# Routing tables for two expert tiles from seven of eight batches, and another order of work ahead of the experts

### Which function is being tuned?

```python
h = layernorm(x) * (1 + ca) + sa
w = exp(tanh(einsum('bsd,btd->bst', h @ W + b, h) * lw)) * off_diag
x = x + ga * (w / (w.sum(-1, keepdims=True) + EPS)) @ h
h = layernorm(x) * (1 + cb) + sb
xf = h.reshape(T, D)
top_vals, top_idx = top_k(xf @ Wg, 2)
top_w = softmax(top_vals)
combine = zeros((T, E)).at[arange(T)[:, None], top_idx].add(top_w)
hid = relu(einsum('td,edf->tef', xf, W1) + b1)
sparse = einsum('te,tef,efd->td', combine, hid, W2) + combine @ b2
shared = relu(xf @ Ws1 + bs1) @ Ws2 + bs2
x = x + gb * (sparse + shared).reshape(B, S, D)
```

### Which lines change?

Two large tiles get their table entries from the counts of seven batches (`early_ranks`, `early_counts`, `early_tiles`) and lead the expert tiles; the remaining large tiles are made from what is left. The order of tiles is large, large, small, small, then large and small in turn. The last batch's sends have a semaphore of their own, and only tiles from the third on wait for it. The last 36 sends stand in one row on GpSimd, with no paced waits. ScalarE copies each front tile's output from PSUM into `h2_t`, in the place of the tile's input, and VectorE adds it to the result later: two tiles before the experts, the other six among the expert tiles. PE, ScalarE and VectorE have another order ahead of the experts.

```diff
+KIND = [0] * FIRST_LARGE + [1] * (SMALL_TILES - LARGE_TILES + FIRST_LARGE) + [1, 0] * (LARGE_TILES - FIRST_LARGE)
...
@@ SyncE
+            sp.wait_ge(early_table_ready, 1)
+            for j in range(FIRST_LARGE):
+                load_weights(j)
+            for par in range(2):
+                sp.wait_ge(scattered[par], 16 * 2 * G * (B // 2 - par))
+            for j in range(FIRST_LARGE):
+                load_rows(j)
             sp.wait_ge(counted, 1)
...
             sp.wait_ge(table_ready, 1)
+            for j in range(FIRST_LARGE, RING):
+                load_weights(j)
             sp.wait_ge(padded, 16 * (E + 1))
+            sp.wait_ge(last_scattered, 16 * 2 * G)
+            load_rows(FIRST_LARGE)
...
@@ GpSimd
+            for _ in range(2 * G - 3 * (G - FIRST) + G // 2):
+                send_next()
             rstd_2(B - 1)
...
-            pool.wait_ge(hidden_ready, 5)
...
-            pool.wait_ge(hidden_ready, 9)
...
-            pool.wait_ge(hidden_ready, 12)
...
+            for _ in range(2 * G - G // 2 + 2 * G):
+                send_next()
...
@@ ScalarE
+            def front_copy(n):
+                act.wait_ge(down_ready, n + 1)
+                nc.scalar.activation(front_y[n], yacc[n % 2], ACT.Copy).then_inc(y_evac, 1)
...
+            split_x(3, 1, shared_rows(3))
+            front_copy(0)
+            relu(2, w_shared, 0)
+            split_x(4, 0, shared_rows(4))
+            front_copy(1)
+            relu(3, w_shared, 1)
             stage_h2t(B - 1, 0)
             stage_h2t(B - 1, 1, xt_ps)
...
@@ VectorE
             count_chosen(B - 2, route_chain[B - 2])
             split_w(0, 0, w_shared)
+            split_x(0, 0, shared_rows(0))
+            split_x(1, 1, shared_rows(1))
             attend(B - 1)
-            split_x(0, 0, shared_rows(0))
+            take_ranks(B - 2)
+            assign(B - 2)
             scale_attended(B - 1)
-            take_ranks(B - 2)
+            split_x(2, 0, shared_rows(2))
             add_attended(B - 1)
-            assign(B - 2)
-            split_x(1, 1, shared_rows(1))
-            split_x(2, 0, shared_rows(2))
-            shared(0)
             moments_2(B - 1)
+            split_x(3, 1, shared_rows(3))
+            early_counts()
             normalise_2(B - 1, last_xhat)
+            split_x(4, 0, shared_rows(4))
             last_rows()
             route_chain[B - 1] = choose(B - 1)
             count_chosen(B - 1, route_chain[B - 1])
+            split_x(5, 1, shared_rows(5))
             take_ranks(B - 1)
-            split_x(3, 1, shared_rows(3))
             assign(B - 1)
...
+            split_x(6, 0, shared_rows(6))
+            early_tiles()
             total_counts()
+            split_x(7, 1, shared_rows(7))
             large_tiles()
...
             small_tiles()
             small_table()
...
+            add_shared_front(0)
+            add_shared_front(1)
...
+            for j in range(2, ROW_TILES - 3):
+                expert(j)
+                large = place_of(j)
+                if rows_of(j) == TILE and large <= FRONT - 2:
+                    add_shared_front(large + 1)
...
@@ PE
             values(B - 1, 1, G - 2)
+            ranks(B - 2)
             values(B - 1, 1, G - 1)
-            ranks(B - 2)
+            shared_up(0)
+            shared_up(1)
             pe.wait_ge(value_used, B)
-            shared_up(0)
             shared_down(0)
-            shared_up(1)
+            early_ranks()
             shared_up(2)
-            pe.wait_ge(rank_used, B - 1)
+            shared_down(1)
+            shared_up(3)
+            pe.wait_ge(early_counted, 1)
             transpose_h2(B - 1, 0, misc, last_xhat)
             transpose_h2(B - 1, 1, xt_ps, last_xhat)
+            shared_down(2)
             gate_logits(B - 1)
-            shared_down(1)
-            ranks(B - 1)
-            shared_down(2)
-            shared_up(3)
-            total_ranks()
             shared_up(4)
             shared_down(3)
+            ranks(B - 1)
             shared_up(5)
+            total_ranks()
             shared_down(4)
...
             shared_down(6)
             pe.wait_ge(counted, 1)
...
+            transpose_rows(0)
             shared_down(FRONT - 1)
+            transpose_rows(1)
+            expert_up(0)
+            expert_up(1)
+            expert_down(0)
+            transpose_rows(2)
+            expert_down(1)
```

More of the change, by code:

```diff
@@ L68, with place_of, rows_of, slot_of @@
 assert LARGE_TILES * TILE <= 2 * T - E * (TILE - 1) + TILE - 1
[L69 to L80, removed]
-def sent_in_all(par):
[L84 to L94, removed]
+assert FIRST_LARGE * TILE <= 2 * (T - S) - E * (TILE - 1) + TILE - 1
+KIND = [0] * FIRST_LARGE + [1] * (SMALL_TILES - LARGE_TILES + FIRST_LARGE) + [1, 0] * (LARGE_TILES - FIRST_LARGE)
+assert len(KIND) == ROW_TILES and sum(KIND) == SMALL_TILES and KIND[-4:] == [1, 0, 1, 0]
+def place_of(j):
+    return sum(k == KIND[j] for k in KIND[:j])
+def rows_of(j):
+    return SMALL if KIND[j] else TILE
+def slot_of(j):
+    return 2 * (place_of(j) % RING) + KIND[j]
+def slot_before(j):
+    return max([i for i in range(j) if slot_of(i) == slot_of(j)], default=None)
+def loads(j):
+    return 16 * (place_of(j) // RING + 1)
+def weight_loads(j):
+    return 16 * (j // SLOTS + 1)
+def sent_before(j):
+    return sum(16 * rows_of(i) // P for i in range(j) if i % RING == j % RING)
+def sent_in_all(par):
+    return sum(16 * rows_of(i) // P for i in range(ROW_TILES) if i % RING == par)
 class Chain:
@@ L169, in adaln_moe @@
         w_exp = [w_ring[:, i * PACK:(i + 1) * PACK] for i in range(RING)]
-        w_exp += [rows_all[:, i * PACK:(i + 1) * PACK] for i in range(CYCLE - RING)]
+        w_exp += [rows_all[:, i * PACK:(i + 1) * PACK] for i in range(SLOTS - RING)]
         normal = [a.rearrange("p (g d) -> p g d", g=G) for a in
@@ L211, in adaln_moe @@
         count = sb("count", [P, E])
+        early_count = sb("early_count", [P, E])
+        taken = sb("taken", [P, E])
+        left = sb("left", [P, E])
+        left_at = sb("left_at", [P, E])
         rest = sb("rest", [P, E])
@@ L214, in adaln_moe @@
         tiles_i = sb("tiles_i", [P, E], I32)
-        sums = sb("sums", [P, 2, 4, E // 2 + E])
+        sums = sb("sums", [P, 3, 4, E // 2 + E])
         row_at = sb("row_at", [P, E + 1])
@@ L234, in adaln_moe @@
             tile_x.append(small_rows[i].rearrange("p (k r) -> p k r", r=ROW))
-        tags = [sb(f"tags{i}", [P, rows_of(i) // P, 2]) for i in range(CYCLE)]
+        tags = [sb(f"tags{i}", [P, K, 2]) for i in range(SLOTS)]
         xt_hi, xt_lo = ([h_hi[par][:, i * TILE:(i + 1) * TILE] for par in range(2)] for i in range(2))
@@ L240, in adaln_moe @@
         last_lo, last_hi = halves_of_q[0:EARLY], halves_of_q[EARLY]
+        front_y = [h2_t[:, n * TILE:(n + 1) * TILE] for n in range(FRONT)]
         hidden = [work[:, i * C * TILE:(i + 1) * C * TILE].rearrange("p (c n) -> p c n", c=C) for i in range(RING)]
@@ L339, in adaln_moe @@
         padded = sem("padded")
-        x_loaded = [sem(f"x_loaded{i}") for i in range(CYCLE)]
-        w_loaded = [sem(f"w_loaded{i}") for i in range(CYCLE)]
+        x_loaded = [sem(f"x_loaded{i}") for i in range(SLOTS)]
+        w_loaded = [sem(f"w_loaded{i}") for i in range(SLOTS)]
         xt_ps_ready = sem("xt_ps_ready")
@@ L478, in _, with load @@
[L478 to L482, removed]
+            sp.wait_ge(last_scattered, 16 * 2 * G)
+            load_rows(FIRST_LARGE)
+            def load(j):
+                before_it = slot_before(j)
+                if before_it is not None:
+                    sp.wait_ge(xt_ps_ready, before_it + 1)
+                    sp.wait_ge(tagged, before_it + 1)
+                load_rows(j)
+                if j >= SLOTS:
+                    sp.wait_ge(y_evac, FRONT + j - SLOTS + 1)
+                load_weights(j)
@@ L485, in _ @@
+            for j in range(FIRST_LARGE + 1, ROW_TILES):
+                load(j)
             for par in range(RING):
@@ L802, in send @@
                     steps = [None, (down_ready, n + 2)]
-                wait_alone(pool, (y_ready, CYCLE * i + pos + 1))
-                for k in range(rows_of(pos) // P):
+                pool.wait_ge(y_ready, j + 1)
+                for k in range(rows_of(j) // P):
                     if paced and steps[k]:
[L806 to L816, removed]
+                        pool.wait_ge(*steps[k])
+                    send_rows(j, k)
+            for j in range(ROW_TILES - 1):
+                send(j, paced=(j < ROW_TILES - 3))
             for k in range(TILE // P):
@@ L1034, in expert_x, with expert_w @@
-            def expert_x(i, pos):
-                act.wait_ge(xt_ps_ready, CYCLE * i + pos + 1)
-                split_x(FRONT + CYCLE * i + pos, pos % 2, xt_ps[:, 0:rows_of(pos)])
-            def expert_relu(i, pos):
-                relu(FRONT + CYCLE * i + pos, w_exp[pos], pos % RING, rows_of(pos))
-            def expert(i, pos):
```

(229 more changed lines are left out.)

201 lines of the change are left out of this document (62 added, 139 removed).

### Where does the old version spend its time?

The page is one execution under the profiler, slowest core; times in us unless marked ns, Lnnn a source line. Parts: engine busy times, 40 slices in busy tenths (PEclk is TensorE's granted clock), DMA queues, the critical chain, the costliest instruction groups (busy, mean ns, idle before and its releaser), DMA issues.

```text
span 646.5 us, 12495 instructions
## 1 busy us (share of the span) xinstructions
PE 612.0 (95%) x4304; PEld 559.0 (86%) x4304; DVE 455.7 (70%) x1416; ACT 399.4 (62%) x637; POOL 339.3 (52%) x342
## 2 busy tenths in 40 slices
PE   4998999999999998987999999999999999999996
PEld 3787888898989897886998999999999999999996
DVE  6869797889898989886785664555445554453778
ACT  3786787878787876544346465565655657565441
POOL 3542605766666666677560475565655555566000
PEclk9998999999999999977999999999999999999999
DMA  7340000111111111111166456656566665611882
GB/s 259 138 162 2 1 1 19 34 34 34 35 34 34 34 39 34 41 43 44 62 201 202 129 184 210 190 179 194 188 208 193 200 190 185 197 54 30 333 338 114
DMA packets 32158, 77.67 MB, mean 120 GB/s; under 512 B 7198, under 2 KB 13630, under 8 KB 31968
## 3 DMA queue, kind: packets, MB, share of 16 engines
q1 hardware_dynamic: 22736, 59.48, 27.8%
q0 software_dynamic: 8640, 16.93, 7.8%
q10 hardware_dynamic: 720, 0.47, 0.2%
HBM read 54.52 MB, written 23.25 MB: 120 GB/s over the span
## 4 chain that ended last, share of the span: by engine, by line
PE 50%; DVE 3%; ACT 0%; issue 0%; DVEq 0%; ACTq 0%
PE value L1981 19%; PE misc L1981 7%; PE score L1771 7%; PE score L1773 7%; PE score L1772 7%; PE value L2032 2%; PE misc L1812 1%; PE value L2071 1%; DVE res L1681 0%; DVE res L1691 0%; DVE rows_all L1185 0%; DVE rows_all L1680 0%; DVE rows_all L1679 0%; DVE rows_all L1677 0%; DVE w_ring L1690 0%
## 5 line engine op out<-in xcount | busy, mean ns | idle before, releaser
L808 POOL DMA_INDIRECT rows_z<-tile_y,tags x138 | 139.2, 1009 | 115.0 <-DVE tile_y L1590 49.6
L1771 PE MATMUL score<-h_hi,h_lo 128*128 128x512 f32 (+1 forms) x252 | 94.5, 375 | 1.9 <-DVE h_hi L1299 1.8
L1799 PE MATMUL value<-w_ring,work 128*128 128x129 f32 x768 | 94.0, 280 | 1.0 <-ACT work L866 0.9
L1799 PEld LDWEIGHTS value<-w_ring,work 128*128 128x128 f32 x768 | 92.0, 196 | 3.3 <-ACT work L866 1.3
L1773 PE MATMUL score<-h_hi,h_lo 128*128 128x512 f32 (+1 forms) x252 | 89.1, 353 | 0.0
L992 ACT ACTIVATE work<-score,w_ring 128x512 f32<-128x512 f32 (+1 forms) x96 | 53.1, 615 | 57.5 <-PE score L1773 56.0
L612 POOL DMA_INDIRECT rows_x<-work,slot x64 | 65.3, 1021 | 40.0 <-issue 15.5
L864 ACT ACTIVATE work<-work 128x1024 f32<-128x1024 f32 x64 | 67.2, 1050 | 30.5 <-DVE work L1195 30.3
L1772 PE MATMUL score<-h_hi,h_lo 128*128 128x512 f32 (+1 forms) x228 | 79.6, 349 | 0.0
L1195 DVE TENSOR_TENSOR work<-score,lw 128x1024 f32<-128x1024 f32 x64 | 76.5, 1215 | 3.5 <-PE score L1773 3.1
L992 ACT ACTIVATE work<-score,w_shared 128x512 f32<-128x512 f32 x64 | 40.3, 684 | 52.3 <-PE score L1773 51.0
(11 more groups left out here) (264 smaller groups left out, 1282.9 us busy)
## 6 DMA issues: line engine op xcount, KB each, us to landing
w_ring<-packs SPq DMA_DIRECT2D x24, 578.0 KB, 3.8
rows_all<-packs SPq DMA_DIRECT2D x23, 578.0 KB, 4.0
lw<-rows_x SPq DMA_DIRECT2D x24, 260.0 KB, 3.8
res<-x SPq DMA_DIRECT2D x7, 512.0 KB, 7.7
h_t<-rows_z SPq DMA_DIRECT2D x3, 1024.0 KB, 11.4
mod<-mod_rows SPq DMA_DIRECT2D x1, 2560.0 KB, 8.7
rows_z<-tile_y,tags POOLq DMA_INDIRECT x142
rows_all<-rows_z SPq DMA_DIRECT2D x2, 1024.0 KB, 13.2
```

Of the source, the lines that this page charges most:

```text
L808: nc.gpsimd.indirect_dma_start(rows_z[:, :], bass.IndirectOffsetOnAxis(ap=tags[pos][:, k, 0:1].bitcast(I32), axis=0), tile_y[par][:, k, :] ...
L1771: nc.tensor.matmul(out, a_lo, b_hi, start=True, stop=False)
L1799: ins = nc.tensor.matmul(value[:, s // 3, c0:c0 + D + 1], prob[:, t % 4, s * P:(s + 1) * P], normal[b % 3][:, t, :], start=(t == 0 and s % ...
```

### How long did it take before?

| what | value |
|---|---|
| time, median of 3 runs | 648.47 us (648.4 to 648.59) |
| the profiled execution, and its span | 648.19 us, 646.5 us |
| TensorE (PE) busy | 612.0 us, 95% |
| VectorE (DVE) busy | 455.7 us, 70% |
| ScalarE (ACT) busy | 399.4 us, 62% |
| GpSimd (POOL) busy | 339.3 us, 52% |
| PE busy from 400 to 500 us | 100.00 us |
| DVE busy from 400 to 500 us | 50.87 us |

### Did it help?

The edit saved 1.5% of the run time.

The kernel takes 638.38 us (median of 8 runs, 636.76 to 639.74) against 648.4 us before (median of 8 runs): a ratio of 0.9845, 95% interval 0.9834 to 0.9856, so 10.0 us less. The profiled execution's span is 636.4 us against 646.5 us.

The account below looks back on a forecast made before the run. TensorE was taken to set the time almost everywhere. Four waits (7.05 us) plus clock (4.7 us) gave 11.7 us; less about 1 us for ranks and 1 us for tables, 9.7 us gained: 639.0 us, between 635.5 and 645.5.

Parts of the forecast that it names:

- The wait of 3.37 us ahead of the last batch's transposes: TensorE's wait on the last batch's normalisation before the experts; a down and an up product (3.74 + 2.75 us) would cover it.
- the 0.87 us ahead of the gate logits: TensorE's wait between the last batch's transposes and the gate logits; a down product put there would cover it.
- The clock: After the longest wait the granted clock is 0.50; without idle it should stay up, gaining 1.8 + 2.9 = 4.7 us.
- The first wait of 1.85 us, ahead of the first shared up product: TensorE's wait on VectorE's split after the last attention values; splitting two tiles before the attention sum would cover its 1.85 us.
- about 1 us for the ranks: Deduction of about 1 us because the ranks now wait for the prefix sums ahead of the last values.
- 1 us off for VectorE's longer table work: Deduction of 1 us from the 11.7 us gain, for VectorE's longer work on the tables.
- The wait of 0.96 us at an expert transpose: TensorE's wait ahead of an expert transpose, 0.96 us, counted in the 7.05 us sum of four waits.
- The way to a slower kernel: Third tile's rows arrive late, TensorE idles some 8 us, clock falls in the expert stage: 652 us; chance of slower 0.08.

### Why the prediction came out so close, and where a step was off

Forecast were 639.0 us (the terms add up to 9.7 us, which from 648.47 us would be 638.8); measured were 638.38 us, 10.0 us less than the kernel before. The main cause was named: time in which TensorE idled, or ran at half clock behind an idle, between the last attention values and the first expert tile. That stretch took 73.16 us before and 63.10 us after. TensorE's idle time in it fell from 6.16 to 1.93 us, and its busy time from 67.00 to 61.17 us, with a mean granted clock of 0.97 instead of 0.88. The rest of the kernel differs by 0.31 us.

- **The wait of 3.37 us ahead of the last batch's transposes** was forecast to be covered by one more down and up product, and is gone whole. So is the 0.87 us ahead of the gate logits. (An up product takes 2.82 us by the trace, not the 2.75 us named; nothing hangs on it.)
- **The clock**, forecast to stay up for a gain of 4.7 us behind that wait: transposes, logits and one down product took 11.64 us with the 0.87 us of idle before and 6.16 us after, which leaves 4.61 us for the clock. The size was right, the reason only in part. With an idle of 2.71 us put back in front of the transposes by delaying VectorE, and the new order kept, the clock fell again but cost only 1.61 us. So an idle of that kind alone doesn't explain some 3 us of the 4.61. What differs is the work behind it: in the new order a down product follows the transposes at once, in the old one a second wait and the logits did. The idle put back was also 0.66 us shorter. Which of these kept the clock low was not tried, so that cause stays open.
- **The first wait of 1.85 us, ahead of the first shared up product, less about 1 us for the ranks**, which moved ahead of the last values and wait for prefix sums there: this step failed. The ranks were mis-sized: they wait 1.80 us, so the idle time at this place is nearly what it was. The piece from these values to the first up product's last matmul still fell from 11.83 to 10.32 us, because of the clock, which the prediction had not counted at this place: it was low twice there before (about 6.8 us in all) and once after (about 3.4 us). So the net, 1.5 us, beat the 0.85 us of the forecast by luck. With the ranks put back behind the values alone this piece took 8.28 us, 2.04 us less than in the change, and the kernel 635.83 us, where the change would take 637.7 us on the same chip.
- **1 us off for VectorE's longer table work** was not paid: from the first expert product on the kernel takes 298.17 us against 298.48. The room came from ScalarE's copies, which let VectorE add six of the eight tiles later: with VectorE evacuating and adding seven of them ahead of the experts again, TensorE waited 2.61 us ahead of the second expert tile's transposes and the kernel took 641.84 us, 4.1 us more.
- **The wait of 0.96 us at an expert transpose** was counted as gained, and 0.66 us of it is still there (356.17 us).
- **The way to a slower kernel**, rows that come late behind the row of last sends, did not happen to the third tile: its rows were issued at 342.57 us and TensorE transposes it at 347.68 us with no wait shown by the profile. Loads of this size took 3.1 us (median), so about 2 us were to spare, an estimate. But it was the right thing to fear. The last send stayed where it was (337.10 us), and with the first two tiles held back for it the kernel took 650.83 us, against 647.75 us for the kernel before on that chip, with a wait of 10.33 us. The order makes the time, and the early tables let it be kept.

The errors leaned both ways: too much gain was counted at the expert transpose, too much cost for VectorE's tables, too little for the ranks, and a clock gain at the first up product was not forecast. The values also begin 0.37 us later than before. That the sum came out better than its terms is luck.

### What carries over to other kernels?

When the busiest engine is pulled forward in a stage, look at what it meets next: here the scatters stayed where they were, and without two tiles that need none of the last batch's the gain of 10 us would have become a loss of 3. Price a wait with what follows it: waits of 2.61 and 2.71 us cost another 1.6 us each at half clock. But closing a wait doesn't always bring the clock back: with a wait of 1.80 us removed the kernel still had its stretch of low clock, on other work, and won little more than the wait. Before a small step is put ahead of large work on an in-order engine, read when its input arrives: the ranks, moved up by one product, cost 2 us.

### What did the runs show of the hardware?

How long the clock stays low, and what that costs, does not follow from the length of the idle before it. With 2.71 us of idle put back in front of the transposes in the new order, the granted clock was low for about 3.4 us, nearly all of it with work, and 1.61 us were lost. After 3.37 us in the kernel before, with transposes, another 0.87 us of idle and the logits' 8-column matmuls behind it, it was low for about 10.2 us, and 4.61 us were lost. After 10.33 us, with the first expert rows held back, it was low for about 10.3 us, but 5.9 us of that lay in the wait itself, where it costs nothing; the transposes and the down product behind it lost 2.1 us. The longest idle was not the dearest.

The clock also fell without a long wait. In the kernel with the ranks put back behind the last values, these two products took 5.45 us (an earlier pair took 3.74 us at full clock) right behind the batch's gate logits, with 0.17 us of idle in front of them. What ran ahead of them were transposes and 8-column matmuls with gaps of under 1 us. The same work does not always bring it: behind the same logits and gaps the first half of these products took 2.02 us at full clock in the change, and 2.82 us with VectorE evacuating the front tiles again. What decides between the two is not shown here; each is one profiled execution.
